# Expert layer of a decoder: front in the attention's schedule, routing beside the tokens, new order of weights, one closing stage

**Profiler page.** One profiled execution on the slowest core, in us unless ns is written; L12 is line 12 of the kernel. 1 busy time (PEld: TensorE's weight loads), 2 busy tenths in 40 slices (PEclk: granted clock), 3 DMA queues, 4 the chain that ended last, 5 costly groups with the idle time before them and its releaser, 6 DMA issues. The chain is left out here.

```text
span 1541.2 us, 27459 instructions
## 1 busy us (share of the span) xinstructions
PE 1313.6 (85%) x9627; PEld 1034.4 (67%) x9627; DVE 1020.0 (66%) x2009; ACT 872.4 (57%) x2183; POOL 471.3 (31%) x626
## 2 busy tenths in 40 slices
PE   5989999997899999878998666899663999999975
PEld 3534444355799999767887444788552988889973
DVE  5788787634465665457668976788546677777743
ACT  5336666763656656442222664788433777777743
POOL 5313222254333434231002654111103244444420
PEclk9979999997999999989998875999975999999997
DMA  3835352000000000030002100222024666666725
GB/s 85 227 61 149 50 74 46 2 4 28 1 2 1 2 1 1 1 116 0 1 1 69 23 1 21 48 51 49 12 66 134 189 207 208 215 205 204 215 80 164
DMA packets 97964, 116.28 MB, mean 75 GB/s; under 512 B 23469, under 2 KB 83235, under 8 KB 97827
## 3 DMA queue, kind: packets, MB, share of 16 engines
q1 hardware_dynamic: 88403, 99.96, 24.6%
q0 software_dynamic: 4416, 12.06, 2.2%
q10 hardware_dynamic: 5008, 2.49, 0.7%
HBM read 88.61 MB, written 16.55 MB: 68 GB/s over the span
## 5 line engine op out<-in xcount | busy, mean ns | idle before, releaser
L827 ACT ACTIVATE sa_probs<-ps 128x512 f32<-128x512 f32 (+1 forms) x304 | 154.4, 579 | 86.1 <-PE ps L780 85.0
L851 DVE TENSOR_REDUCE sa_top<-ps 128x2 f32<-128x1024 f32 (+3 forms) x160 | 171.9, 1115 | 39.1 <-PE ps L756 25.3
L2489 PE MATMUL ps<-me_h,me_w_parts 128*128 128x256 f32 x1104 | 141.9, 289 | 18.4 <-issue 16.9
L2489 PEld LDWEIGHTS ps<-me_h,me_w_parts 128*128 128x128 f32 x1104 | 137.1, 193 | 23.1 <-issue 20.1
L3043 ACT ACTIVATE room<-ps,cx_top 128x154 f32<-128x154 f32 x256 | 97.0, 388 | 89.8 <-DVE cx_top L3107 89.8
L2503 PE MATMUL ps<-me_w_parts,me_mid 128*128 128x256 f32 x1104 | 136.3, 283 | 5.8 <-DVE me_result L2583 5.6
L2503 PEld LDWEIGHTS ps<-me_w_parts,me_mid 128*128 128x128 f32 x1104 | 132.3, 188 | 9.8 <-issue 9.7
L2553 ACT ACTIVATE me_full<-ps,me_b 128x256 f32<-128x256 f32 x184 | 94.6, 514 | 70.0 <-PE ps L2489 66.9
L2566 DVE TENSOR_TENSOR me_w_parts<-me_chunk,me_w_parts 128x1024 fp32r<-128x1024 f32 x92 | 118.1, 1284 | 17.1 <-ACT me_w_parts L2530 14.7
L2595 DVE TENSOR_TENSOR me_mid<-me_full,me_mid 128x256 fp32r<-128x256 f32 x184 | 84.3, 462 | 67.0 <-ACT me_mid L2555 62.0
L2905 POOL TENSOR_TENSOR room<-room 128x512 f32<-128x512 f32 x64 | 66.7, 1042 | 173.6 <-DVE room L3115 173.5
(11 more groups left out here) (456 smaller groups left out, 3433.1 us busy)
## 6 DMA issues: line engine op xcount, KB each, us to landing
me_chunk<-in_L_ffn_W_dram SPq DMA_DIRECT2D x92, 512.0 KB, 5.3
sa_k<-scr_k SPq DMA_DIRECT2D x48, 128.0 KB, 4.5
sa_q<-scr_q SPq DMA_DIRECT2D x96, 64.0 KB, 4.4
cn_qd<-cn_qh SPq DMA_DIRECT2D x60, 64.0 KB, 2.0
scr_q<-room SPq DMA_DIRECT2D x6, 512.0 KB, 4.9
scr_k<-room SPq DMA_DIRECT2D x6, 512.0 KB, 5.3
me_b<-in_L_ffn_b_dram SPq DMA_DIRECT2D x23, 128.0 KB, 4.6
x<-in_x_dram SPq DMA_DIRECT2D x4, 512.0 KB, 6.2
```

What stands on the lines that cost most here:

```text
L827: act.activation(probs[:, step % self.PROBS, h0:h0 + many, 0:w], src[:, :, 0:w], ACT.Exp, scale=DH ** -0.5).then_inc(exped.sem, 1)
L851: dve.tensor_reduce(top2[:, k % 2, k0 // 512, h0:h0 + many, sb % HBLK], src[:, :, 0:w], AX.X, ALU.max).then_inc(freed.sem, 1)
L2489: last = pe.matmul(ps[:, MID + n % 4, 0:RT], w[:, u % 2, 0, i, DM * k + P * b:DM * k + P * b + P], h[:, u % 2, j, k, :], start=(m == 0), s ...
```

**Old kernel.**

- time, median of 3: 1544.39 us (1540.24 to 1544.46)
- profiled execution: 1542.99 us, span 1541.2 us
- busy in the span: PE, PEld, DVE, ACT, POOL: 85%, 67%, 66%, 57%, 31%
- granted TensorE clock, mean: 0.929 of full
- DMA, mean: 75 GB/s
- end of the cross attention (last add to x): 1111.01 us
- first product of the first expert tile: 1181.68 us
- PE busy and granted clock, 1112 to 1140 us: 16.06 of 28.00 us, 0.60
- the same, 1140 to 1183 us: 15.47 of 43.00 us, 0.63
- the same, 1200 to 1300 us: 93.62 of 100.00 us, 1.00
- the same, 1488 to 1506 us: 5.41 of 18.00 us, 0.73
- 1533 to 1541.2 us (store of x): PE, DVE and ACT idle, DMA 0.77 busy, 256 GB/s

**Computes.**

```python
x = x + _L1_xattn_ref(_layernorm(x), ctx_768, ...)        # 16 heads of 16
x = x + _L1_ffn_ref(_layernorm(x), ...)
def _L1_ffn_ref(x, W_in, b_in, W_gate, b_gate, W1, b1, W2, b2, W_out, b_out):
    t = (x @ W_in + b_in).reshape(B * S, -1)              # 2048 x 256
    logits = t @ W_gate + b_gate                          # 8 experts
    probs = jax.nn.softmax(logits, axis=-1)
    topv, topi = jax.lax.top_k(probs, 2)
    topv = topv / jnp.sum(topv, axis=-1, keepdims=True)
    route = jnp.zeros_like(probs).at[arange[:, None], topi].set(topv)
    mid = jax.nn.relu(jnp.einsum('nd,edh->neh', t, W1) + b1)   # h = 1024
    eout = jnp.einsum('neh,ehd->ned', mid, W2) + b2
    moe_out = jnp.einsum('ne,ned->nd', route, eout)
    return moe_out @ W_out + b_out
```

**Modification.**

- Front: a new class forms the layer's small weights, normalizes and turns the tokens, and makes the logits alone. It lies in the cross attention's schedule, in two parts: tiles 0 to 11 behind the last exponential, tiles 12 to 15 behind the last add.
- Tokens: the hidden rows (256 columns, the bias as a third product of three rows) are made on TensorE while VectorE forms the routing; ScalarE copies them out.
- Weights: W1 of the next tile is loaded and split ahead of W2 of this one; the results of a tile are taken after block 1 instead of block 4, and each half is scattered by itself.
- End: collecting and storing are part of the experts' block, with loads and stores in smaller pieces.

```diff
...
+class MoeFront:
+
+
+    PARTS = ((NT - 3, range(0, NT - 4)), (NT - 1, range(NT - 4, NT)))
...
+    @staticmethod
+    def normal_engine(t):
+        return "ACT" if t % 4 == 3 else "DVE"
...
-    def sync_stores(self, sp, tokens, b1_cols):
-        sp.wait_ge(self.s["bias_set"].sem, self.s["bias_set"].at(1))
-        sp.dma_start(b1_cols.rearrange("e p k -> p e k"),
-                     self.bias[:, 0:E8 * HB].rearrange("p (e k) -> p e k", e=E8)).then_inc(self.s["b1_sent"].sem, 16)
-        for g in range(NG):
-            sp.wait_ge(self.s["token_set"].sem, self.s["token_set"].at(4 * g + 4))
-            sp.dma_start(tokens.rearrange("(t p) d -> p t d", p=P)[:, 4 * g:4 * g + 4, :],
-                         self.token[:, 4 * g:4 * g + 4, 0:D]).then_inc(self.s["sent"].sem, 16)
...
+    def store_biases(self, sp, b1_cols):
+        self.wait(sp, "bias_set", 1)
+        sp.dma_start(b1_cols.rearrange("e p k -> p e k"), self.bias[:, 0:E8 * HB].rearrange("p (e k) -> p e k", e=E8)
+                     ).then_inc(self.s["b_sent"].sem, 16)
...
+    def bias_turn(self, pe):
...
+    def gate(self, pe):
...
+    def part(self, i):
+        tiles = self.PARTS[i][1]
+        return slice(tiles[0], tiles[-1] + 1)
+
+    def variance(self, dve, i):
+        a = self.part(i)
+        dve.tensor_scalar(self.ve[:, a], self.mv[:, a, 1], EPS, None, ALU.add).then_inc(self.s["varied"].sem, 1)
+
+    def root(self, act, i):
+        a = self.part(i)
+        self.wait(act, "varied", i + 1)
+        act.activation(self.sd[:, a], self.ve[:, a], ACT.Sqrt).then_inc(self.s["rooted"].sem, 1)
...
+    def normal_dve(self, dve, t):
+        dve.tensor_scalar(self.xn[:, t, :], self.c.x[:, t, :], self.mv[:, t, 0:1], self.rstd[:, t:t + 1],
+                          ALU.subtract, ALU.mult).then_inc(self.s["xn_dve"].sem, 1)
...
+    def turn(self, pe, g, k):
+        n = KD * g + k
+        for name, engine in (("xn_dve", "DVE"), ("xn_act", "ACT")):
+            self.wait(pe, name, sum(self.normal_engine(t) == engine for t in range(4 * g + 4)))
+        if n >= 2:
+            self.wait(pe, "xt_set", n - 1)
+        for j in range(4):
+            last = pe.transpose(self.c.ps[:, n % 2, P * j:P * j + P], self.xn[:, 4 * g + j, P * k:P * k + P], self.c.ident[:, :])
+        last.then_inc(self.s["turned"].sem, 1)
+
+    def xt_copy(self, act, g, k):
+        n = KD * g + k
+        self.wait(act, "turned", n + 1)
+        act.activation(self.xt[:, k, 512 * g:512 * g + 512], self.c.ps[:, n % 2, :], ACT.Copy).then_inc(self.s["xt_set"].sem, 1)
+
+    def logit(self, pe, g):
+        self.wait(pe, "xt_set", KD * g + KD)
+        if g == 0:
+            self.wait(pe, "gate_set", 1)
+        for t in range(4 * g, 4 * g + 4):
+            for k in range(KD):
+                last = pe.matmul(self.c.ps[:, self.L_BANK, E8 * t:E8 * t + E8], self.xt[:, k, P * t:P * t + P],
+                                 self.w[:, k, D:WL], start=(k == 0), stop=(k == KD - 1))
+        last.then_inc(self.s["logit"].sem, 1)
+
+    def add_gate(self, dve):
+        self.wait(dve, "logit", NG)
+        self.wait(dve, "gate_set", 2)
+        dve.tensor_tensor(self.logits[:, :, :], self.c.ps[:, self.L_BANK, 0:NT * E8].rearrange("p (t e) -> p t e", e=E8),
+                          self.b_logit[:, :].unsqueeze(1).to_broadcast([P, NT, E8]), ALU.add).then_inc(self.s["logits"].sem, 1)
...
+    def sync_store(self, sp, tokens, g):
+        sp.wait_ge(self.s["token_set"].sem, self.s["token_set"].at(4 * g + 4))
+        sp.dma_start(tokens.rearrange("(t p) d -> p t d", p=P)[:, 4 * g:4 * g + 4, :],
+                     self.token[g % 2][:, :, :]).then_inc(self.s[("sent_even", "sent_odd")[g % 2]].sem, 16)
+
+    def wait_sent(self, eng, g):
+        s = self.s[("sent_even", "sent_odd")[g % 2]]
+        eng.wait_ge(s.sem, s.at(16 * (g // 2 + 1)))
...
     def tensor(self, pe):
...
+        c, ps, front = self.c, self.c.ps, self.front
+        for t in range(NT):
+            if t >= 4:
+                pe.wait_ge(self.s["token_set"].sem, self.s["token_set"].at(t - 3))
+            bank = ps[:, self.H_BANK + t % 4, 0:D]
             for k in range(KD):
...
+                pe.matmul(bank, front.xt[:, k, P * t:P * t + P], front.w[:, k, 0:D], start=(k == 0), stop=False)
+            pe.matmul(bank, front.ones_r[:, :], front.b_parts[:, :], start=False, stop=True).then_inc(self.s["hidden"].sem, 1)
+            if t == 4:
+                pe.wait_ge(self.s["counted"].sem, self.s["counted"].at(1))
+                pe.matmul(ps[:, self.PLACE, 0:E8], front.before[:, :], self.count[:, :], start=True, stop=True)
+                pe.matmul(ps[:, self.PLACE, E8:2 * E8], front.ones[:, :], self.count[:, :], start=True, stop=True
+                          ).then_inc(self.s["summed"].sem, 1)
         for i in range(LISTS):
             if i % 8 == 0:
                 pe.wait_ge(self.s["hot_b"].sem, self.s["hot_b"].at(i // 8 + 1))
             if i == 0:
                 pe.wait_ge(self.s["scaled"].sem, self.s["scaled"].at(2))
...
+        for t in range(NT):
+            act.wait_ge(self.s["hidden"].sem, self.s["hidden"].at(t + 1))
+            if t >= 8 and t % 4 == 0:
+                self.wait_sent(act, t // 4 - 2)
+            act.activation(self.token[t // 4 % 2][:, t % 4, :], self.c.ps[:, self.H_BANK + t % 4, 0:D], ACT.Copy
+                           ).then_inc(self.s["token_set"].sem, 1)
         act.wait_ge(self.s["gap"].sem, self.s["gap"].at(1))
         act.activation(self.gone[:, 1, :], self.gone[:, 0, :], ACT.Exp).then_inc(self.s["exped"].sem, 1)
...
         for q in range(LISTS // 8):
             a = slice(8 * q, 8 * q + 8)
-            dve.tensor_tensor(self.one_b[:, a, :], self.iota_b[:, :].unsqueeze(1).to_broadcast([P, 8, P]),
+            if q == 0:
+                dve.wait_ge(self.s["hidden"].sem, self.s["hidden"].at(NT // 2))
+            dve.tensor_tensor(self.one_b[q], self.front.iota_b[:, :].unsqueeze(1).to_broadcast([P, 8, P]),
                               self.slot_b[:, a].unsqueeze(2).to_broadcast([P, 8, P]), ALU.is_equal
...
+class Collect:
+
+
+    GROUPS = ((0, 1), (1, 1), (2, 2), (4, 4), (8, 4), (12, 4))
+    STORES = ((0, 4), (4, 4), (8, 4), (12, 2), (14, 1), (15, 1))
...
+    def load(self, eng, j):
+        for g, (t, n) in enumerate(self.GROUPS):
+            r0 = N * j + P * t
+            eng.dma_start(self.got[:, j, t:t + n, :], self.results[r0:r0 + n * P, :].rearrange("(t p) d -> p t d", p=P)
+                          ).then_inc(self.got_in[j][g].sem, 16)
...
+    def store(self, sp):
+        for t, n in self.STORES:
+            sp.wait_ge(self.added.sem, self.added.at(t + n))
+            sp.dma_start(self.out_rows.rearrange("b (t p) d -> p (b t) d", p=P)[:, t:t + n, :], self.c.x[:, t:t + n, :]
+                         ).then_inc(self.sent.sem, 16)
+        sp.wait_ge(self.sent.sem, self.sent.at(16 * len(self.STORES)))
...
+        SPLITS = {2: (0,), 5: (1,), HB - 1: (2, 3)}
+
+        def chunk_at(layer, u, q):
+
+            if layer == 0:
...
+            layer, u, q = owner[n]
...
         def chunks_at(u, b):
 
-            return [n for n in (4 * u + q for q in SPLITS.get(b, ())) if n < 4 * TILES]
+            soon = [chunk_at(0, u + 1, q) for q in range(2)] if u + 1 < TILES else []
...
-                for u in range(TILES):
-                    e = sp.value_load(pr.expert[0:1, u:u + 1], min_val=0, max_val=E8 - 1)
-
-                    def weights(q):
-                        n = 4 * u + q
...
-                        sp.dma_start(dst, src).then_inc(w_in[n % BUF].sem, 16)
-                    weights(0)
-                    weights(1)
+                for g in range(NG // 2):
+                    pr.sync_store(sp, tokens, g)
...
+
+                def biases(u, e):
                     if u >= BUF:
...
-                    weights(3)
+
+                e = expert(0)
+                weights(0, 0, e, 0)
+                weights(0, 0, e, 1)
+                biases(0, e)
+                for g in range(NG // 2, NG):
+                    pr.sync_store(sp, tokens, g)
+                for u in range(TILES):
+                    if u + 1 < TILES:
+                        after = expert(u + 1)
+                        weights(0, u + 1, after, 0)
+                        weights(0, u + 1, after, 1)
+                        biases(u + 1, after)
+                    weights(1, u, e, 0)
+                    weights(1, u, e, 1)
+                    e = after
+                scattered(sp)
+                collect.load(sp, 0)
+                collect.store(sp)
 
             @block.gpsimd
...
-                    pool.wait_ge(added.sem, added.at(SUB * (u + 1)))
                     for a in range(SUB):
+                        pool.wait_ge(added.sem, added.at(SUB * u + a + 1))
...
-                pr.pool_constants(pool)
                 pr.pool_scale(pool)
-                pool.wait_ge(pr.s["sent"].sem, pr.s["sent"].at(16 * NG))
```

(137 more changed lines are left out.)

440 lines of the change are left out of this document (242 added, 198 removed).

**Forecast.** The prediction took one chain, not an engine's throughput, to bound the kernel where the change acts. Its terms, 25 + 4 + 1 + 2 + 2.5 + 5, summed to 39.5 us, so 1505 us, range 1493 to 1520.

**After the run.** Faster: a run takes 4.1% less time than it did.

The changed kernel takes 1480.17 us (1474.60 to 1483.06, 4 runs) where the one before takes 1544.24 us (1540.24 to 1544.46, 4 runs): a ratio of 0.9587, 95% interval 0.9564 to 0.9610, or 64 us less. The forecast was 1505 us with a range from 1493 to 1520, so the direction was right and the size too small.

The account below looks back on a forecast made before the run.

Parts of the forecast that it names:

- Steady expert tiles: Expert tiles once the pipeline is full: claimed to be bound by PE, with 1 us gained.
- Filling: Start of the experts' pipeline: the second tile's products waited 6.12 us for weights; the new order returns 4 us.
- Front, forecast 25 us: From the attention's last add to the first gather: routing starts near 1122, gather near 1148, 25 us gained.
- What follows the last add: Between last add and routing: only the last four tiles' normals, turns and logits, about 8 us.
- The attention grew: Cross attention's full schedule: some 3 us of turns, logits and gate products push into it.
- The hidden products: Beside the routing: sixteen tiles take 17 us, and 3 to 5 more while the granted clock is low.
- the routing took: Routing ahead of the first gather: claimed to take about 26 us instead of 23.5.
- the list products: In the routing: they stand behind the hidden products in PE's order, so the routing takes longer.
- End, forecast 9.5 us: Closing stage: scatter and block end 2 us, smaller first piece 2.5 us, store 5 us.
- The store beside the additions: After the last add: 8.3 us of store; with one tile left about 3 remain, 5 us gained.
- The smaller first pieces: First load of results, 5.22 us before: a quarter of the data in the first piece gives 2.5 us.
- The block end: Last scatter to loads of results: a scatter no longer queued and a block end less give 2 us.

**Why the prediction was right in direction and too small.**

The forecast of 39.5 us less was a sum of six terms, and 64 us were measured.

**Steady expert tiles, forecast 1 us: this is the step that failed.** It said that these tiles are bound by TensorE. They were not: TensorE worked 93.62 of 100 us there, and in tiles 2 to 19 of the 23 the first products started 0.10 us after VectorE had split the last chunk of that tile's W1 (made its low part). TensorE's own work takes 11.94 us per tile, the period after the change, where it is busy for 100.00 of 100 us; the period before was 13.42 us. In the stage from the first product to the last result 30.3 us went away, 2.4 of them in the filling. Two things made up the 1.48 us, a third was hidden behind them, and runs tell them apart:

- The old order made a loop. A tile's first products feed ScalarE and VectorE, whose list ends with the split of the next tile's W1, which the next first products need. With GpSimd's additions left out of the kernel before, this loop runs at 12.61 us. With only the old order put back into the changed kernel, where the results are taken early, it runs at 12.63 us, and the kernel takes 1496.73 us instead of 1480.17. So the order costs about 0.69 us per tile against the 11.94.
- GpSimd's addition of the output bias fell on VectorE's last splits, at the end of that loop: one split took 1.59 us instead of 1.23 and one subtraction 0.95 instead of 0.42. Leaving the additions out moved the kernel before from 1540.04 to 1528.18 us and the period from 13.42 to 12.61. So this cost the other 0.8 us. The Trainium skill's "GPSIMD Engine Reference", section 8, says that GpSimd shares its interfaces to SBUF with VectorE, and that instructions of VectorE with two inputs from SBUF contend; by that rule, the trace agrees, as both slowed instructions read two tiles in SBUF, and GpSimd's own took 1.74 us where it takes 0.94 in the changed kernel. The changed kernel still makes these additions; they follow the results, and with the results taken early they no longer meet a split. A subtraction still takes 0.95 us beside them, but TensorE lists no wait for it.
- The results of a tile were taken late, after block 4 of the eight blocks of hidden columns of a later tile, and TensorE's second products wait for them. In the kernel before such waits are listed (5.6 us in 18 tiles) but set nothing, as the loop above does not run through them: with late results and no additions the period is 12.61 us, with early results and the additions 12.63. In the new order it shows. With only the late results put back the changed kernel takes 1496.17 us, at a period of 12.45.

So each edit alone leaves the other's limit. The new order alone, put into the kernel before, gave 12.1 us (1527.96 against 1540.04), and then the wait for the results set the 12.45 us. The early results alone, with the old order, leave 12.63. Only both reach 11.94. From the first product to the last result the changed kernel loses 17.2 us with the old order and 13.2 with the late results. The main cause of the measured 64 us is thus the expert tiles, with 30.3 us of the trace and both edits needed; next come the front and the end with 16 us each.

**Filling, forecast 4 us:** the second tile's products start 2.4 us sooner. The mechanism held: the wait of 6.12 us for the weights is gone, but one of 2.8 us for the tile's rows took its place.

**Front, forecast 25 us, measured 15.9.** The routing starts 27.2 us sooner after the last add, 38.4 against 11.3 us, and about half of this is due to 12 of the 16 tiles being worked off in the attention's tail: with all 16 behind the last add the stretch took 25.7 us. That the other half comes from the loads and hidden products taken out of the stretch follows by difference; no run put these back. Four terms were put too low, by 9 us together. What follows the last add took 11.3 us, not 8: the logits of tiles 8 to 11 still stood there (1.95 us from 1112.26), with the last four tiles' turns behind them, and the last logits took 3.58 us at a granted clock of 0.50, where 16 such products take 1.85 at 1.00. The attention grew by 5.3 us, not 3. Of this 2.6 are in its tiles 3 and 4, where nothing had been expected (after the first scores, the add to x of tile 2 starts at 45.3 us where it was 45.5, that of tile 4 at 65.5 where it was 62.9): GpSimd makes the constants and the three rows of the bias there, one short instruction after another, and the add and the copy of the attention wait behind them.

Timeline of GpSimd in the changed kernel, the copy of tile 3, the first constant, the last bias row, then the attention's next add and copy:

```profile
988.84 0.54 POOL L3714 COPY cn_rest<-cn_p 128x416 f32<-128x416 f32 x1 [6.85 <-ACT cn_p L3844]
989.32 0.20 POOL L2096 MEMSET mf_ones<- 128x128 f32 x1
...
998.83 0.72 POOL L2129 TENSOR_TENSOR mf_b_parts<-mf_b_in,mf_term 3x256 fp32r<-3x256 f32 x1
999.62 0.73 POOL L3710 TENSOR_TENSOR x<-x,cn_bb 128x256 f32<-128x256 f32 x1
1000.29 0.54 POOL L3714 COPY cn_rest<-cn_p 128x416 f32<-128x416 f32 x1
```

From 989.32 to 999.55 it does nothing for the attention. That this is the 2.6 us is read from the trace; no run moved these instructions. The hidden products took 24.1 us for 16 tiles (1120.83 to 1144.95) where 20 to 22 were forecast, as each third product, of three rows, costs 0.46 us more per tile (a period of 1.37 us against 0.91 before), so the routing took 28.3 us instead of 26. It was the store of the last hidden rows that the gather waited for; the forecast had the list products in that place, and the list was complete 1.8 us earlier. From the first gather to the first product it took 1.1 us more.

**End, forecast 9.5 us, measured 15.7.** The store beside the additions gave 6.1 us, forecast 5. The smaller first pieces gave 0.2, forecast 2.5, since later pieces came late instead. The block end was forecast at 2 us together with the separate scatters, and gave 9.3: no queue moved anything from 1497.5 us to 1505.89 before. With experts and closing stage in two blocks again, the gap is 9.07 us instead of 2.72 and the kernel takes 1489.07 us, so 6.35 of the 9.3 us are the block end's; the last scatter's earlier start after the last result (0.27 us where it was 1.55) can account for 1.3 more, and what the rest is stays open.

**What to carry to other kernels.**

An engine at 93% in a steady loop is not the bound: compare the period with the engine's own work, here 13.42 with 11.94 us, and look for an instruction of another engine that ends at the same small distance before each restart, here 0.10 us. That distance tells more than the listed idle time: with GpSimd's additions left out the kernel before listed no wait at this place, and the split still set the period. Where two waits stand in one loop, taking one away lets the other show, so try them together before judging either. Work on an otherwise idle engine is not free when it falls on the last step of the loop, or ahead of the one instruction that others wait for.

**What the runs showed of the hardware.**

- A wait of TensorE costs more than its idle time in the profile. A wait of 0.27 us lengthened the tile by 0.51, one of 0.44 by 0.69, and in the kernel before 0.76 and 0.27 stand beside 1.48: about 0.22 to 0.25 us more for each. The listed waits are not a full account either: in the kernel before without GpSimd's additions one of 0.27 us is listed per tile, and the period is 0.67 us above 11.94. The Trainium skill's "TensorE: Matmul & The Clock Gate", section "Single matmul latency", gives a single bf16 product 398 cycles at 2.4 GHz on top of one cycle for each column; should a restart pay this part, it is an estimate of 0.17 us, less than these runs show for their products of split fp32. Why a restart costs this much was not tested.
- A block end cost 9.07 us from the last result to the next block's load, when GpSimd had started scatters in it, and 2.72 without a block end. The block end at 1112 us, behind an attention in which GpSimd started no transfer, took 0.27 us from VectorE's last instruction (1112.18) to SyncE's first issue (1112.45). The last block end of the kernel before, behind a block in which GpSimd started none either, took 0.27 us as well (1532.93 to 1533.20). That GpSimd's scatters are the reason is the reading of these ends; no run took the scatters alone away.
- The granted clock stayed at 0.50 from 1121 to 1138 us while TensorE was busy 15.96 of 17.00 us, mostly with products of 8 columns, in the kernel with the whole front behind the last add. Sixteen of these products took 1.85 us where the clock was 1.00 (from 1109.23 in the changed kernel) and 3.58 us here.
